# Loading the residual x1 during the expert tiles instead of in the combining pass

## The edit

The buffer of x1 becomes one tile of 64 KB per partition that lives through both stages. The sync engine issues a load of 512 tokens (512 KB) in `expert_tiles` at tile 7 and at every fourth tile after it, 16 in all, without a wait, after the load of slots and ahead of the weights in the program order. `combine` loads only the sums, and GpSimd waits once, at its start, for all of x1.

```diff
+            def load_x1(i):
+
+                part = ahead["x1"].shape[1] // 16
+                assert TOKENS == 16 * 4 * P and part == 4 * C
+                sp.dma_start(ahead["x1"][:, bass.ds((i - 7) * (part // 4), part)].rearrange("p (j c) -> p j c", c=C),
+                             x1_dram[bass.ds((i - 7) * P, 4 * P), :].rearrange("(p j) c -> p j c", p=P))\
+                    .then_inc(ahead["x1_loaded"], 16)
...
                 load_x(i + 4, par)
+                if par == 3 and not (isinstance(i, int) and i < 7):
+                    load_x1(i)
                 n = i + 4 if isinstance(i, int) and i < 0 else i + 2
...
-def combine(nc, acc_dram, x1_dram, ahead, out):
+def combine(nc, acc_dram, ahead, out):
...
-        x1 = [sb(f"x1{p}", [P, SUBS, C]) for p in range(DEPTH)]
+        x1 = ahead["x1"][:, :].rearrange("p (i j c) -> p i j c", i=tiles, j=SUBS)
...
                 sp.dma_start(acc[i % DEPTH][:, :, :], rows(acc_dram, i)).then_inc(acc_loaded[i % DEPTH], 16)
-                wait(sp, res_ready, i - DEPTH + 1)
-                sp.dma_start(x1[i % DEPTH][:, :, :], rows(x1_dram, i)).then_inc(x1_loaded[i % DEPTH], 16)
...
         def _(pool):
+            pool.wait_ge(ahead["x1_loaded"], 16 * tiles)
             pool.memset(minus_half[:, :], -0.5).then_inc(half_ready, 1)
...
-                pool.wait_ge(x1_loaded[s % DEPTH], 16 * (s // DEPTH + 1))
-                pool.tensor_tensor(res[s % DEPTH][:, :, :], normal[s % 2][:, :, :],
-                                   x1[s % DEPTH][:, :, :], ALU.add).then_inc(res_ready, 1)
+                pool.tensor_tensor(res[s % DEPTH][:, :, :], normal[s % 2][:, :, :], x1[:, s, :, :], ALU.add).then_inc(res_ready, 1)
...
+                 "x1": sb("c_x1", [P, TOKENS // P * C]), "x1_loaded": ctx.enter_context(nc.semaphore("c_x1_loaded"))}
```

More of the change, by code:

```diff
@@ L1196, in _, with expert_tiles @@
             steps(pool, body, 0, *LOOP, END)
-def expert_tiles(nc, tiles, parts, slots, dst, weights, own_s, out_biases, tile_of, gates, ahead):
+def expert_tiles(nc, tiles, parts, slots, dst, weights, own_s, out_biases, tile_of, gates, ahead, x1_dram):
     C = dst.shape[1]
@@ L1565, in combine @@
         b_ps = [ctx.enter_context(nc.psum_tensor(f"c_b_ps{p}", [P, SUBS, C], F32)) for p in range(2)]
-        x1_loaded = [sem(f"x1_loaded{p}") for p in range(DEPTH)]
         half_ready = sem("half_ready")
@@ L1745, in sandwich @@
         ahead = {"eye": eye, "b_out": sb("c_b_out", [3 * (E + 1), C], F32R),
-                 "gates": sb("c_gates", [P, NT, 3 * (E + 1)], F32R), "b_ready": ctx.enter_context(nc.semaphore("c_b_ready"))}
-        expert_tiles(nc, TILES, 2, slots_x, sum_y, w_split, own_s, out_biases, tile_of, gates, ahead)
-        combine(nc, sum_y, x1_dram.rearrange(tokens), ahead, out.rearrange(tokens))
+                 "gates": sb("c_gates", [P, NT, 3 * (E + 1)], F32R), "b_ready": ctx.enter_context(nc.semaphore("c_b_ready")),
+                 "x1": sb("c_x1", [P, TOKENS // P * C]), "x1_loaded": ctx.enter_context(nc.semaphore("c_x1_loaded"))}
+        expert_tiles(nc, TILES, 2, slots_x, sum_y, w_split, own_s, out_biases, tile_of, gates, ahead,
+                     x1_dram.rearrange(tokens))
+        combine(nc, sum_y, ahead, out.rearrange(tokens))
 def kernel(**inputs):
```

## What the kernel has to compute

```python
x = x + layernorm(attn(layernorm(x), ...))        # the result is x1 below
x = x + layernorm(ffn(layernorm(x), ...))

def ffn(x, ...):                                   # E = 8 experts, top 2
    scores = softmax(x @ gate_w.T + gate_b)
    top_w, top_i = top_k(scores, 2)
    gate_dense = sum(one_hot(top_i, 8) * top_w[..., None], axis=1)
    # each expert: (silu(x @ w1.T + b1) * (x @ w3.T + b3)) @ w2.T + b2
    y = einsum('etd,te->td', outs_of_all_experts, gate_dense)
    z = (silu(x @ ws1.T + bs1) * (x @ ws3.T + bs3)) @ ws2.T + bs2
    return y + z
```

## The kernel as it stood

| what | value |
|---|---|
| time, median of 3 runs | 1165.63 us (1164.04 to 1171.86) |
| the profiled execution's own time | 1167.16 us |
| its span | 1165.3 us |
| TensorE busy over the span | 998.3 us (86%) |
| VectorE busy | 884.2 us (76%) |
| GpSimd busy | 772.7 us (66%) |
| first load of sums in the combining pass | issued at 1090.80 us, 3.69 us long |
| moved from 1090 us to the end | 25.22 MB, mean 332 GB/s |

### Its profile

One profiled execution on the slowest core, in us unless ns is written; L12 is line 12 of the kernel. 1 busy time (PEld: TensorE's weight loads), 2 busy tenths in 40 slices (PEclk: granted clock), 3 DMA queues, 4 the chain that ended last, 5 costly groups with the idle time before them and its releaser, 6 DMA issues. The chain is left out here.

```text
span 1165.3 us, 23279 instructions
## 1 busy us (share of the span) xinstructions
PE 998.3 (86%) x6344; PEld 883.9 (76%) x6344; DVE 884.2 (76%) x2213; ACT 568.1 (49%) x1027; POOL 772.7 (66%) x790
## 2 busy tenths in 40 slices
PE   4658999999999999999995775969999999999452
PEld 3546878887888788878785665969999999998331
DVE  6688888998899889988986233757776777776486
ACT  4355556655665566556543432424443444444265
POOL 2355787779777877787677531457766767666498
PEclk9779999999999999999998877989999999999655
DMA  5331444344434442344232137588778878887697
GB/s 187 89 99 49 142 149 125 101 135 142 132 96 133 140 144 89 128 140 153 73 119 74 69 130 253 123 221 166 114 117 205 164 165 197 169 203 149 193 399 299
DMA packets 109813, 174.06 MB, mean 149 GB/s; under 512 B 13741, under 2 KB 77896, under 8 KB 109512
## 3 DMA queue, kind: packets, MB, share of 16 engines
q1 hardware_dynamic: 78136, 121.02, 32.5%
q0 software_dynamic: 26592, 35.67, 17.6%
q10 hardware_dynamic: 5040, 16.85, 3.8%
HBM read 173.53 MB, written 78.21 MB: 216 GB/s over the span
## 5 line engine op out<-in xcount | busy, mean ns | idle before, releaser
L1521 POOL DMA_INDIRECT sum_y<-e_y,e_row_at x142 | 223.5, 1574 | 43.9 <-issue 41.1
L1353 PE MATMUL e_h_ps<-e_z_hi,e_w 128*128 128x256 f32 x1136 | 218.1, 285 | 18.9 <-DVE e_h L1436 10.8
L1353 PEld LDWEIGHTS e_h_ps<-e_z_hi,e_w 128*128 128x128 f32 x1136 | 182.1, 192 | 22.2 <-DVE e_h L1436 11.1
L1165 POOL DMA_INDIRECT slots_x<-f_xf,f_at x128 | 138.1, 1079 | 35.5 <-issue 35.5
L1353 PE MATMUL e_h_ps<-e_z_lo,e_w 128*128 128x256 f32 x568 | 160.5, 283 | 0.0
L1397 ACT ACTIVATE e_act_h<-e_h_ps,e_w 128x256 f32<-128x256 f32 x142 | 67.3, 475 | 187.6 <-PE e_h_ps L1353 162.6
L1369 PE MATMUL e_y_ps<-e_w,e_h_hi 128*128 128x256 f32 x568 | 118.4, 292 | 1.1 <-DVE e_h_lo L1443 1.1
L574 PE MATMUL f_h_ps<-f_f_hi,f_w_hi 128*128 128x512 f32 x256 | 108.4, 423 | 6.7 <-ACT f_h_room L720 3.9
L1436 DVE SCALAR_TENSOR_TENSOR e_h<-e_h_ps,e_w,e_act_h 128x256 f32<-128x256 f32 x142 | 68.1, 483 | 60.7 <-ACT e_act_h L1397 58.5
L852 DVE RECIPROCAL f_den<-f_den 128x256 f32<-128x256 f32 (+1 forms) x48 | 109.2, 2279 | 0.6
L1353 PEld LDWEIGHTS e_h_ps<-e_z_lo,e_w 128*128 128x128 f32 x568 | 108.3, 191 | 0.0
(11 more groups left out here) (221 smaller groups left out, 2993.8 us busy)
## 6 DMA issues: line engine op xcount, KB each, us to landing
e_w<-w_split SPq DMA_DIRECT2D x71, 514.0 KB
e_w<-w_split SPq DMA_DIRECT2D x71, 512.0 KB
e_w<-w_split ACTq DMA_DIRECT2D x71, 512.0 KB
e_x_in<-slots_x SPq DMA_DIRECT2D x71, 260.0 KB
f_x_in<-x SPq DMA_DIRECT2D x16, 512.0 KB, 5.3
f_x_res<-x SPq DMA_DIRECT2D x16, 512.0 KB, 4.7
x_dram<-f_x_room SPq DMA_DIRECT2D x16, 512.0 KB, 2.9
sum_y<-f_y SPq DMA_DIRECT2D x32, 256.0 KB, 2.2
```

The source lines that it names most:

```text
L1165: pool.indirect_dma_start(out=slots_x[:, :], out_offset=bass.IndirectOffsetOnAxis(ap=at[p][:, j, k:k + 1], axis=0), in_=xf[p][:, j, :], in ...
L1353: last = pe.matmul(h_ps[q][:, which, :], w13(p, q, part)[:, which, c, :], z[p % 2][:, c, :], start=(n == 0), stop=(n == 5))
L1521: pool.indirect_dma_start(out=dst[:, :], out_offset=bass.IndirectOffsetOnAxis(ap=row_at[p][:, j:j + 1], axis=0), in_=y[p][:, j, :], in_off ...
```

## A guess before measuring

It took VectorE to bound the combining pass and TensorE to be busy 75.26 of 80 us in the expert tiles; 1165.6 - 4 + 2 = about 1163.5 us, predicted as 1163 us, range 1157 to 1170 us.

## Timing with the edit

Run time went up by 0.62%.

The changed kernel takes 1172.37 us (median of 20 runs, 1168.1 to 1176.97) against 1164.6 us for the kernel before in the same comparison (20 runs, 1160.72 to 1171.86): a ratio of 1.0062, 95% interval 1.0047 to 1.0076. It is slower by about 7 to 8 us, where 1163 us was forecast. The profiled execution took 1171.52 us, with a span of 1169.7 us.

What follows compares the result with a forecast made beforehand.

Steps and rivals of the forecast that it cites:

- the cost of the loads in the expert tiles: Expert tiles: sixteen loads of x1 mostly fit beside other transfers; two of eight weight waits lengthen by about 1 us, +2 us.
- the free fifth: Expert tiles: transfer share is 0.80, so sixteen loads of 1.3 us, 21 us over more than 300 us, fit in the rest.
- two of eight waits: Changes of expert: the activation waited for weights eight times, 21.5 us in all; two waits grow by about 1 us each.
- VectorE sets the pace of the combining pass: Combining pass: VectorE takes 3.78 us a tile without idle time, about 60 us for sixteen tiles, with no x1 transfer in it.
- the waits for sums: Combining pass: VectorE's three gaps of 0.92, 1.47 and 1.06 us should close without x1 traffic, -3.45 us.
- The size of that gain, 4 us: Combining pass: closed gaps of 3.45 us plus half a microsecond from the first tile of sums, about 4 us gained.
- The half microsecond for an earlier first tile of sums: Start of the combining pass: first sums land without x1 loads around them, saving an estimated half microsecond of 3.69 us.
- the load stands ahead of the weights in the same queue: Expert tiles: x1 loads precede the weights in one queue at every fourth tile, so changes of expert may feel them, +2 us.
- The strongest way to a loss: Expert tiles: all sixteen loads delay TensorE by 1.3 us each, +21 us, about 1182 us; slower by over 1% got 0.07.

## Afterwards

### Why the prediction was wrong

The main cause of the loss: the loads of x1 that land in the stretch of a change of expert delay what the next tiles need there, the weights of the new expert above all, and TensorE stands still longer. The same sixteen loads of 512 KB placed where no expert changes took 1160.26 us against 1164.8 us for the kernel before (ratio 0.996, 0.9942 to 0.9978); at every fourth tile in a nearly equal program they took 1171.89 against 1167.06 us (1.0039, 1.0021 to 1.0057); fourteen of them placed at the changes took 1173.69 against 1164.8 us (1.007). The place of the loads is shown to be the cause by these times. That the weights are what is late is read from single traces: TensorE waited for them 7.8 us with the loads away from the changes, 7.9 to 8.6 us in three executions of the kernel before, 11.1 us in the change and 15.4 us with the loads at the changes. With the loads behind the weights, from ScalarE, or at every fourth tile in the program with short loops this wait was 7.9 to 9.1 us, though those kernels lost as much; only TensorE's waits for all causes keep the kernels apart, at most 20.6 us with no load at a change and at least 21.5 us with full loads there.

The step that failed is the cost of the loads in the expert tiles. It was put at 2 us, as two of the waits for weights lengthened by 1 us each, because the loads would fit into the free fifth of a stage in which the 16 DMA engines have a mean busy share, the transfer share, of 0.80. The runs put it at 8 to 9 us. With one load in place of sixteen the ratio to the kernel before was 0.9992 and with all of them 1.0062, which is 0.70% or 8.2 us; at every fourth tile against away from the changes it is 0.79% or 9.2 us, each good to 2 or 3 us by the intervals.

Two things in that step were wrong. The share was an average over two different conditions. Within one expert the engines of the transfers had room (0.71), and there the step was right: with seven loads issued in 67 us the share rose to 0.83 and TensorE stayed busy for 67.00 of 67 us. Around most changes of expert there was no room: 1.03 over 14 us at tile 33 in the kernel before and 1.07 to 1.10 in windows of 7 to 12 us around the four changes after it, since each change loads two sets of weights of 1.5 MB, one for each buffer. And the number of waits was too small: a load at every fourth tile meets each of the seven changes once, and not two of eight waits. Spread over those seven loads, 8 to 9 us are 1.2 to 1.3 us a load, an estimate, and the fourteen loads placed at the changes cost about 1 us each (1173.69 - 1160.26 = 13.43 us); the 1 us taken for each wait was not far off.

Other steps:
- That VectorE sets the pace of the combining pass and that the waits for sums would close was right. All of them went, and the additions follow every 3.77 us.
- The size of that gain, 4 us, was too large for the typical run. It rested on three waits of 3.45 us in one trace; two more executions of the kernel before took 73.79 and 72.86 us from the first load of sums to the end, against 74.50 us in that trace, and the changed kernel 72.15 us. The gain is 0.7 to 2.4 us, 1.6 us in the mean. Even against that one trace it is 2.35 us and not 4: VectorE made part of its waits good, as the addition right behind the last of them followed after 3.26 us where the steady pace is 3.77. The half microsecond for an earlier first tile of sums was not there either: from the issue of its load to the first addition it took 3.78 us before and 3.67 us after.
- That the load stands ahead of the weights in the same queue, which the prediction took for the danger, made no difference that shows: with the loads behind the weights the time was 1173.47 us, with the loads issued from ScalarE 1174.98 us, against 1166.54 us before (ratios 1.0063 and 1.0067). The Trainium skill says in "DMA: Bandwidth & Descriptors", section "Issuing engines are not separate DMA queues", that transfers run on the same 16 engines and interleave whichever engine started them. These runs agree: moving the loads to another queue, with a ratio of 1.0067 where the change has 1.0062, gained nothing.
- The strongest way to a loss that the prediction named was all sixteen loads delaying TensorE by 1.3 us each, 21 us. The direction was that one; the sum was less than half of it, because the nine loads within one expert are free by these runs.

What stays open: the traces show only a part of the 8 to 9 us. The four profiles with full loads at every fourth tile lost 29.9 us at the changes in the mean, and the five without a load at a change 24.6 us, a difference of 5.3 us. The profiled execution of the kernel before was 2.6 us above its median, and that of the changed kernel 0.9 us below its own, so this pair differs by 4.4 us and not by 7.8; where the rest of the loss falls in the other executions no trace shows. The kernel with a quarter of the bytes (1169.29 us against 1166.54 us, 1.0031) lost about half of what the change lost, so bytes may not be the whole price of a load, and shorter loops in the sync engine's program may give a part of a per cent of their own. No single trace settles sizes here: the stalls at the changes of the kernel before took 24.4, 28.0 and 23.7 us above the steady pace in three executions, so the sizes rest on the repeated times, and the traces only show where.

A part of the stall has nothing to do with the loads. At the first two changes of expert TensorE waits for VectorE, which stands still until scatters have landed: 9.4 to 10.5 us of TensorE's 19.0 to 20.6 us of waits in three executions of the kernel before. Across all the kernels these waits came to 8.4 to 11.9 us and did not follow the loss.

### What to carry to other kernels

Before a transfer is moved into another stage, cut that stage into its conditions and read the transfer share of each: an average of 0.80 was 0.71 where the loads were free and 1.03 to 1.10 around the changes of expert where they cost time. Then count how many of the transfers meet the full stretches: here it was one at each of seven changes. A transfer that is not urgent belongs into the steady stretches and not on a fixed period; here its place alone was worth about 0.8%. And a wait that one trace shows is one draw: the waits for sums that made the expected gain, 3.45 us in one execution, came to 3.11 and 1.85 us in two more.

### What the runs showed of the hardware

- Seven loads of 512 KB were issued within 67 us in addition to a stage in which TensorE was busy all the time, the transfer share rose from 0.71 to 0.83, and TensorE lost nothing.
- At the four last changes of expert the share stood at 1.07 to 1.10 at only 300 to 324 GB/s in the kernel before (windows of 7 to 12 us), where the combining pass reached 399 GB/s at 1.02: there a full share does not mean the highest rate. The stretch mixes weights, slots and the scatters with addition; which of these lowers the rate was not tried.
- The granted clock from 18 to 36 us was 1.00 in one profile of the kernel before, the higher level of 2.4 GHz throughout, and 0.91 in two others of the same kernel, so a part of the stretch at the lower one of 1.2 GHz, and the first pass started its first output 2.8 us earlier in the first.
